# A mixer stage: turned context loaded, the gate product moved behind the context product, and two chains of layer-norm statistics interleaved

## What was changed

The context is loaded a second time, already turned (the host lays it out so for the cross-attention, too), two tiles at a time, and TensorE no longer transposes it; ScalarE's copy of the transposes is half as wide. The product of context and x swaps its operands. The untransposed context is waited for only where the mix product uses it (tile i rather than tile i+2). TensorE makes the gate logits after the context product rather than first in the step, and ScalarE copies them after the gelu. On VectorE, the statistics of chain 0 are spread between the adds and the norms, the add of chain 1 comes ahead of the norm of chain 1, and the statistics of chain 1 follow at the end.

```diff
--- before.py
+++ after.py
@@ -94,6 +94,12 @@
 
     g = t.c // 4
     return (g if t.static else t.j * 2 + g), g % 2, (g // 2 + 1 if t.static else t.j + (g // 2 + 1))
+
+
+def two(t):
+
+    g = t.c // 2
+    return (g if t.static else t.j * 4 + g), g % 2, (g // 2 + 1 if t.static else t.j * 2 + (g // 2 + 1))
 
 
 def skewed(eng, step, before, after, kind=Tile, peeled=4, pause=None):
@@ -1754,7 +1760,7 @@
             put(ts(offset, state[:, 0:1], v["rho"], None, ALU.mult))
 
 
-def memory_and_mixer(nc, stage, k, x_in, ctx_in, k_all, v_all, qt_all, eta_col, w_out_t, coef, offset, f, xs):
+def memory_and_mixer(nc, stage, k, x_in, ctx_in, turned_in, k_all, v_all, qt_all, eta_col, w_out_t, coef, offset, f, xs):
 
 
 
@@ -1764,7 +1770,6 @@
         sb, ps, sem = mk.sb, mk.ps, mk.sem
         coef_t = sb("coef_t", [P, 2, NT])
         mine = sb("mine", [P, 2, NT])
-        off_in = sb("off_in", [P, 2, NT])
         ones64 = sb("ones64", [P, F])
         off = sb("off", [P, NT])
         kc_bd = sb("kc_bd", [P, 2, 2, F])
@@ -1773,9 +1778,11 @@
         mem = sb("mem", [P, 2, D])
         read = sb("read", [P, 2, P])
         xm = sb("xm", [P, 4, D])
-        xct = sb("xct", [P, 2, 2, P])
+        ct = sb("ct", [P, 2, 2, P])
+        xt = sb("xt", [P, 2, P])
         g_bd = sb("g_bd", [P, 2, 2, S])
         r = [sb(f"r{n}", [P, 2, D]) for n in range(2)]
+        off_in = r[0][:, 0, :].rearrange("p (b n) -> p b n", b=2)
         stats = [sb(f"stats{n}", [P, 6]) for n in range(2)]
         mv = [sb(f"mv{n}", [P, 2, 2]) for n in range(2)]
         ve = [sb(f"ve{n}", [P, 2, 1]) for n in range(2)]
@@ -1793,7 +1800,9 @@
         passed_dve, passed_pe, passed_pool = sem("passed_dve"), sem("passed_pe"), sem("passed_pool")
         x_loaded = [sem(f"x_loaded{i}") for i in range(2)]
         c_loaded = [sem(f"c_loaded{i}") for i in range(2)]
+        ct_loaded = [sem(f"ct_loaded{i}") for i in range(2)]
         stored = [sem(f"stored{i}") for i in range(2)]
+        ct_v = turned_in.rearrange("(g n) p t -> g p n t", n=2)
         x_v, c_v = (t.rearrange("(g n p) d -> g p n d", p=P, n=4) for t in (x_in, ctx_in))
         middle, begin = HALF, HALF + 3
         block = mk.block()
@@ -1817,6 +1826,12 @@
                     if t.after(8):
                         sp.wait_ge(summed[0], t.count(less=5))
                     sp.dma_start(x[:, slot, :, :], x_v[n]).then_inc(x_loaded[slot], 16)
+                t = i + 6
+                if t.exists() and t.c % 2 == 0:
+                    n, slot, uses = two(t)
+                    if t.after(4):
+                        sp.wait_ge(h_ready, t.count(less=3))
+                    sp.dma_start(ct[:, slot, :, :], ct_v[n]).then_inc(ct_loaded[slot], 16)
                 t = i + 4
                 if t.exists() and t.c % 4 == 0:
                     n, slot, uses = four(t)
@@ -1886,10 +1901,6 @@
                 if i.static and i.c == begin + 4:
                     pe.wait_ge(f.counts_read, 1)
                 spin()
-                t = i + -3
-                if t.exists():
-                    pe.wait_ge(f.yt_copied, t.count())
-                    nc.tensor.matmul(gate_ps[:, 384:392], yt[:, t.slot(2), :], f.w_gate[:, :], start=True, stop=True).then_inc(f.logits_ready, 1)
                 t = i + 3
                 if t.exists():
                     pe.wait_ge(read_copied, t.count())
@@ -1898,10 +1909,17 @@
                     nc.tensor.matmul(out_ps[:, 0:D], read[:, t.slot(2), :], w_out_t, start=True, stop=True).then_inc(out_ready, 1)
                 t = i + 1
                 if t.exists():
+                    n, slot, uses = two(t)
+                    if t.c % 2 == 0:
+                        pe.wait_ge(ct_loaded[slot], uses * 16)
                     pe.wait_ge(turn_copied, t.count())
                     if t.after(1):
                         pe.wait_ge(g_ready, t.count(less=1))
-                    nc.tensor.matmul(h_ps[:, 0:P], xct[:, t.slot(2), 1, :], xct[:, t.slot(2), 0, :], start=True, stop=True).then_inc(h_ready, 1)
+                    nc.tensor.matmul(h_ps[:, 0:P], ct[:, slot, t.c % 2, :], xt[:, t.slot(2), :], start=True, stop=True).then_inc(h_ready, 1)
+                t = i + -3
+                if t.exists():
+                    pe.wait_ge(f.yt_copied, t.count())
+                    nc.tensor.matmul(gate_ps[:, 384:392], yt[:, t.slot(2), :], f.w_gate[:, :], start=True, stop=True).then_inc(f.logits_ready, 1)
                 t = i + 5
                 if t.exists():
                     s2 = t.slot(2)
@@ -1913,6 +1931,8 @@
                 t = i
                 if t.exists():
                     n, slot, uses = four(t)
+                    if t.c % 4 == 0:
+                        pe.wait_ge(c_loaded[slot], uses * 16)
                     pe.wait_ge(g_ready, t.count())
                     if t.after(1):
                         pe.wait_ge(summed[1], t.count(less=1))
@@ -1928,13 +1948,9 @@
                 spin()
                 t = i + 2
                 if t.exists():
-                    n, slot, uses = four(t)
-                    if t.c % 4 == 0:
-                        pe.wait_ge(c_loaded[slot], uses * 16)
                     pe.wait_ge(normed[0], t.count())
                     if t.after(1):
                         pe.wait_ge(turn_copied, t.count(less=1))
-                    nc.tensor.transpose(turn_ps[:, P:2 * P], c[:, slot, t.c % 4, :], k["ident"][:, :])
                     nc.tensor.transpose(turn_ps[:, 0:P], xm[:, t.slot(4), :], k["ident"][:, :]).then_inc(turned, 1)
                 t = i + -2
                 if t.exists():
@@ -1961,10 +1977,6 @@
             act.wait_ge(setup_copied, 2)
 
             def step(i):
-                t = i + -3
-                if t.exists():
-                    act.wait_ge(f.logits_ready, t.count())
-                    act.copy(f.logit[:, bass.ds(t.n, 1), :].rearrange("p a e -> p (a e)"), gate_ps[:, 384:392]).then_inc(f.logits_copied, 1)
                 t = i + 1
                 if t.exists():
                     act.wait_ge(h_ready, t.count())
@@ -1974,6 +1986,10 @@
                         rows = slice(b * S, (b + 1) * S)
                         ge = act.activation(g_bd[rows, t.slot(2), b, :], h_ps[rows, rows], ACT.Gelu_apprx_tanh)
                     ge.then_inc(g_ready, 1)
+                t = i + -3
+                if t.exists():
+                    act.wait_ge(f.logits_ready, t.count())
+                    act.copy(f.logit[:, bass.ds(t.n, 1), :].rearrange("p a e -> p (a e)"), gate_ps[:, 384:392]).then_inc(f.logits_copied, 1)
                 t = i + 5
                 if t.exists():
                     act.wait_ge(m_ready, t.count())
@@ -1992,7 +2008,7 @@
                     act.wait_ge(turned, t.count())
                     if t.after(2):
                         act.wait_ge(h_ready, t.count(less=2))
-                    act.copy(xct[:, t.slot(2), :, :], turn_ps[:, 0:2 * P].rearrange("p (a n) -> p a n", a=2)).then_inc(turn_copied, 1)
+                    act.copy(xt[:, t.slot(2), :], turn_ps[:, 0:P]).then_inc(turn_copied, 1)
                 t = i + -2
                 if t.exists():
                     act.wait_ge(f.yt_ready, t.count())
@@ -2058,6 +2074,11 @@
                     f.keep_counts(dve, counts, 0)
                     routing.append(f.place(dve, 0))
                 first, second = i + 3, i
+
+                def part(n, t, which):
+                    if t.exists():
+                        statistics(n, t, which)
+
                 if first.exists():
                     dve.wait_ge(out_ready, first.count())
                     n, slot, uses = four(first)
@@ -2068,6 +2089,12 @@
                     if t.after(4):
                         dve.wait_ge(summed[1], t.count(less=4))
                     norm(0, t, xm[:, t.slot(4), :])
+                part(0, first, 0)
+                pull(2)
+                if second.exists():
+                    dve.wait_ge(mix_ready, second.count())
+                    add(1, second, xm[:, second.slot(4), :], mix_ps[:, 0:D])
+                part(0, first, 1)
                 t = i + -1
                 if t.exists():
                     n, slot, uses = four(t)
@@ -2075,14 +2102,12 @@
                         dve.wait_ge(stored[slot], (uses - 1) * 16)
                         dve.wait_ge(f.yt_ready, t.count(less=5))
                     norm(1, t, y[:, slot, t.c % 4, :])
-                if second.exists():
-                    dve.wait_ge(mix_ready, second.count())
-                    add(1, second, xm[:, second.slot(4), :], mix_ps[:, 0:D])
-                for part in range(3):
-                    pull(2)
-                    for n, t in enumerate((first, second)):
-                        if t.exists():
-                            statistics(n, t, part)
+                part(0, first, 2)
+                part(1, second, 0)
+                pull(2)
+                part(1, second, 1)
+                pull(2)
+                part(1, second, 2)
 
```

(2 more changed lines are left out.)

## The computation

```python
# memory: M is the state after all 64 steps, q the queries of the 64 tokens
mem_out = jnp.einsum('btf,bfd->btd', q, M)
out = jnp.einsum('btd,ed->bte', mem_out, Wout)
output = x + out                       # the caller adds x once more
...
def _L1_xattn_ref(x, w1, w2):          # called with (x, ctx_1024, ctx_1024)
    h = jnp.einsum('eth,efh->etf', x, w1)
    g = jax.nn.gelu(h, approximate=True)
    return jnp.einsum('etf,efh->eth', g, w2)
...
logits = xt @ Wr + br                  # top-1 gate of the experts
...
x = _layernorm(x + _L1_attn_ref(x, ...), axis=-1)
x = _layernorm(x + _L1_xattn_ref(x, ctx_1024, ctx_1024), axis=-1)
x = _layernorm(x + _L1_ffn_ref(x, ...), axis=-1)
```

## The kernel as it stood

| | before |
|---|---|
| median of 3 runs | 1880.19 us |
| profiled execution, its own time | 1873.94 us |
| its span | 1872.1 us |
| busy: TensorE / VectorE / ScalarE / GpSimd | 1328.5 / 1304.2 / 1105.9 / 1091.0 us |
| GpSimd roots of the mixer, 128 | 69.1 us, 553 ns each |
| bytes moved | 151.97 MB |

### One profiled run, no edit

How to read it: one execution, slowest core, us unless ns; L and a number is a source line. 1 busy time by engine, 2 the same in 40 slices (tenths; PEclk the granted TensorE clock), 3 DMA queues, 4 the chain that set the end, 5 groups by cost and what they waited for, 6 DMA issues and landing times. The chain is left out here.

```text
span 1872.1 us, 59729 instructions
## 1 busy us (share of the span) xinstructions
PE 1328.5 (71%) x18195; PEld 1072.5 (57%) x18196; DVE 1304.2 (70%) x4877; ACT 1105.9 (59%) x3183; POOL 1091.0 (58%) x1562
## 2 busy tenths in 40 slices
PE   6999995988878865999850899800002887859991
PEld 4667674666666655999850577600001665649991
DVE  5999996677788765445634566568886677755575
ACT  4677773677767754777652455545454565536674
POOL 3777776233225785777774344338973454877663
PEclk9999998899999987999975899955555998979995
DMA  2444443311112222333535254500000421323344
GB/s 77 111 115 106 115 112 85 106 50 50 51 43 61 83 70 68 91 97 98 157 105 160 56 109 91 90 11 1 1 1 18 165 67 52 89 71 87 89 117 121
DMA packets 201591, 151.97 MB, mean 81 GB/s; under 512 B 20586, under 2 KB 188906, under 8 KB 201066
## 3 DMA queue, kind: packets, MB, share of 16 engines
q1 hardware_dynamic: 188130, 122.73, 25.2%
q0 software_dynamic: 13312, 27.49, 4.5%
HBM read 76.14 MB, written 65.14 MB: 75 GB/s over the span
## 5 line engine op out<-in xcount | busy, mean ns | idle before, releaser
L1100 POOL DMA_INDIRECT expert_outputs<-ffn_run_y_all,ffn_run_ids x224 | 219.1, 978 | 87.0 <-issue 46.1
L1130 PE MATMUL ffn_run_up_ps<-ffn_run_xt,ffn_run_w_now 128*128 128x128 f32 x1792 | 249.7, 284 | 26.4 <-ACT ffn_run_w_now L1167 13.2
L1130 PEld LDWEIGHTS ffn_run_up_ps<-ffn_run_xt,ffn_run_w_now 128*128 128x128 f32 x1792 | 224.8, 197 | 38.4 <-ACT ffn_run_xt L1166 28.2
L848 POOL DMA_INDIRECT tokens_by_expert<-ffn_x_all,ffn_dest x192 | 190.4, 992 | 53.4 <-issue 49.5
L402 POOL TENSOR_TENSOR cross_k_ex<-cross_kt,k_pack 128x256 f32<-128x256 f32 x128 | 76.6, 620 | 194.7 <-ACT cross_kt L601 194.5
L1139 PE MATMUL ffn_run_y_ps<-ffn_weights,ffn_run_h 128*128 x1216 | 173.7, 277 | 0.7 <-DVE ffn_run_y_all L1275 0.5
L1876 PE MATMUL mixer_m_ps<-mixer_mine,mem_state_coef 128*64 128x64 f32 x4 | 0.5, 334 | 226.8 <-DVE mixer_off_in L2013 226.8
L1139 PEld LDWEIGHTS ffn_run_y_ps<-ffn_weights,ffn_run_h 128*128 128x128 f32 x1216 | 155.2, 194 | 1.1 <-issue 1.1
L1167 ACT COPY ffn_run_w_now<-ffn_weights 128x512 f32 x224 | 139.4, 622 | 0.0
L1621 POOL TENSOR_TENSOR recur_prod<-ffn_weights,recur_cv 128x124 f32<-128x124 f32 (+46 forms) x62 | 95.3, 1537 | 67.0 <-DVE recur_cv L1709 64.4
L1258 DVE TENSOR_TENSOR ffn_run_h<-ffn_run_up_ps,ffn_run_act 128x256 f32<-128x256 f32 x144 | 61.0, 423 | 99.8 <-ACT ffn_run_act L1174 79.7
(11 more groups left out here) (333 smaller groups left out, 4608.3 us busy)
## 6 DMA issues: line engine op xcount, KB each, us to landing
ffn_run_x<-tokens_by_expert SPq DMA_DIRECT2D x56, 260.0 KB
tokens_by_expert<-fill_zeros SPq DMA_DIRECT2D x32, 292.5 KB, 2.9
ffn_run_yg<-expert_outputs SPq DMA_DIRECT2D x16, 512.0 KB, 4.2
memory_rows<-products_row SPq DMA_DIRECT2D x15, 390.0 KB, 10.1
ffn_weights<-memory_rows SPq DMA_DIRECT2D x15, 390.0 KB
tokens_by_expert<-fill_zeros SPq DMA_DIRECT2D x32, 162.5 KB, 2.6
ffn_weights<-in_pack_ffn SPq DMA_DIRECT2D x1, 4112.0 KB, 14.4
self_turned<-in_x_turned SPq DMA_DIRECT2D x64, 64.0 KB, 1.8
```

The costliest lines, as they stand in the source:

```text
L848: pool.indirect_dma_start(xs[h], bass.IndirectOffsetOnAxis(ap=self.dest[:, r, t:t + 1], axis=0), self.x_all[:, t, :], None)\
L1100: pool.indirect_dma_start(ys, bass.IndirectOffsetOnAxis(ap=ids[:, t:t + 1], axis=0), y_all[:, t, :], None)\
L1130: mm = nc.tensor.matmul(up_ps[t.slot(2)][:, c * P:(c + 1) * P], w_now[:, t.slot(2), c * P:(c + 1) * P], xt[:, t.slot(2), :], start=True, s ...
```

## A guess before measuring

The prediction took the TensorE-ScalarE round trip, with a second loop nearly as long, to bound the 2.67 us mixer steps. Context wait 4 plus steps 12 made 16 us saved, hence 1864 us, range 1854 to 1874.

## Timing with the edit

Faster: a run takes 1.3% less time than it did.

The changed kernel takes 1856.35 us (median of 6 runs, 1853.62 to 1859.96) where the kernel before takes 1880.09 us (1879.31 to 1886.00): ratio 0.9868, interval 0.9851 to 0.9885, 23.7 us faster. Its profiled execution took 1857.03 us, with a span of 1855.3 us.

What follows compares the result with a forecast made beforehand.

Steps and rivals of the forecast that it cites:

- the round trip of TensorE and ScalarE: Mixer steps until the first routing: said to bound the 2.67 us step; the change takes about 0.5 us out of it.
- a second loop: Mixer step: the pair of roots begins only when both variances are there, 1.16 us idle, and lasts 1.06 us.
- The new step: Plain mixer step after the change: VectorE's 2.0 us plus perhaps 0.3, estimated 2.3 to 2.35 us, 0.33 less.
- The context wait: Mixer, the 4.18 us wait for context behind the expert weights: shrinks, context being wanted two steps later, giving 4 us.
- Routing and scatters: Later mixer steps: routing is VectorE's own; once scattering starts, GpSimd alone repeats every 2.73 us and nothing is gained.
- 12 for the steps: Mixer, some 35 steps other than the context wait: 0.33 us less each, 12 us in all.
- The strongest way to the other side: Mixer: VectorE's step stretches to 2.8 us, 0.13 us over some 40 steps, ending near 1885 us; slower given 0.05.

## Afterwards

### Why the prediction was right in its direction, and too small

**The main cause.** Plain mixer steps fell from 2.67 to 2.21 us because two loops, both near 2.67 us, were shortened together until VectorE's own work was left: over 40 us of the changed kernel it waits for no other engine, and TensorE, close behind, waits for VectorE's norm of x in 16 of 18 steps. With VectorE's old order put back in the changed kernel the steps took 2.61 us and the kernel 1874.6 us; with the gate product put back first they took 2.46 us and it 1866.2 us; with the context transposed on TensorE as before, 2.34 us and 1869.3 us, the rest of that loss being waits for the context. VectorE's order alone, added to the kernel before, left the steps at 2.67 us and the kernel at 1875.9 us against 1879.0. The changed kernel takes 1856.4 us. In the mixer's tiles it is 19.2 and 23.7 us shorter than in two traces of the kernel before, and 23.7 us by the timed medians.

**The bound, read rightly.** The prediction named the round trip of TensorE and ScalarE, led by the gate product's wait for the copy of the turned y, and a second loop through the pair of late roots that is nearly as long. Both were shown, each by undoing what shortens it in the changed kernel: the first loop alone made steps of 2.46 us there, the second alone 2.61 us.

**The new step, a size that was off.** The prediction expected steps of 2.3 to 2.35 us, because VectorE would come close to the bound with 2.0 us of work and 0.3 us of newly exposed latency in the second chain. That VectorE sets the step is borne out by its waits, none of them for another engine. Both terms were somewhat too large: it is busy 34.41 of 40 us in 18 steps, 1.91 us a step, and the exposed wait is 2.8 us in 17 steps, 0.16 each. The first 10 tiles and the 27 plain ones together gave 3.7 and 11.2 us, 14.9 where 12 were forecast.

**The context wait, the step that failed.** The prediction had the 4.18 us wait for the context behind the expert weights shrink by 4 us, as the context is wanted two steps later. It grew to 9.84 us, and tiles 10 to 12 took 3.6 us more. The load's other end was missed: the new load of turned context waits for a free slot, in the same queue and ahead of the 4.6 MB of weights, so that these were issued at 1463.76 us and not at 1453.99, and the context behind them at 1474.67 and not at 1465.38. Of these 9.8 us, 3 lie ahead of the mixer; counted from its first readout copy the weights were 6.8 us later. From the weights' issue to the product that wanted the context it was 19.0 us before and 18.4 us after, so the time of issue decides. What the first tiles had gained went into the longer wait: up to tile 12 both kernels take about the same time, 35.4 and 35.3 us. With the weights issued seven steps earlier the wait was gone and the kernel took 1845.0 us, 11.4 less.

The Trainium skill, page "DMA: Bandwidth & Descriptors", section "Queues, rings and completion order", says that each DMA engine takes the descriptors of a ring in order. The trace agrees: the two loads of weights had landed 13.2 and 14.7 us after their issues, at about 1477 and 1479 us, and the product waiting for the 0.26 MB of context issued behind them started at 1482.14 us.

**Routing and scatters, expected to give nothing.** For the scatter stretch the forecast was that GpSimd alone repeats every 2.73 us. The steps after do take 2.73 us, but before, TensorE also waited for the context in three of them, 3.4 us in all; with the context wanted later these waits are gone, and the stretch went from 43.2 to 40.3 us. The routing was called VectorE's own, but VectorE stood idle in it for 6.7 of 36 us, 2.5 of them ahead of the norm of x for roots that it had asked for late; after, it is idle for 2.6 of 30.5 us and never for such a root. The stretch went from 35.6 to 30.6 us; with VectorE's old order in the changed kernel it took 37.0 us, and with the new order alone in the kernel before 32.8 us, so most of this gain goes with VectorE's order. TensorE's granted clock, 0.86 in this stretch before and 1.00 after, is not the cause: with the weights issued early it was 0.89, and the stretch took 30.9 us.

**The sum.** Forecast: 4 for the context wait and 12 for the steps, 16 us. In the first trace of before against the one after: 14.9 for the steps, minus 3.6 for the context wait, 5.0 for the routing, 2.9 for the scatters, 19.2 us. The range of 1854 to 1874 us holds 1856.35, in part by luck: a loss was taken for a gain, two gains were left out, and these errors went against each other.

**The strongest way to the other side** was that the second chain's latencies and its add, which waits for a later context product, stretch VectorE's step to 2.8 us. The steps became shorter, not longer. The add waited for that product for 1.2 us in 60, and the latency was half of what had been allowed.

**Open.** The turned context and the later wait for the plain one were only taken back together, so their 13 us are not split; the recurring context waits in that kernel (6.8 us in 60, none in the changed one) suggest that a good part is the later wait, which is not shown by a run. Those waits come in part from VectorE's new order: that order alone in the kernel before, with steps of 2.67 us as ever, raised them from 0.5 to 4.1 us in 60. Neither the gate product's new place nor the turned context was tried alone in the kernel before. That VectorE rather than TensorE sets the new step is read from the waits of one stretch, and no run shortened either by itself. The 6 us by which the first profiled run of the kernel before lies under its median lie partly in stages ahead of the mixer and were not traced to a cause.

### What to carry to other kernels

Before a change to one wait in a pipelined loop, measure every loop that closes in about one period: with two near 2.67 us, shortening only one of them left steps of 2.46 to 2.67 us, and shortening both gave 2.21 us. Then ask of each engine whether it ever waits for another one: TensorE, marked busy for 39.68 of 40 us, still waited for VectorE, and VectorE, at 34.41, waited for none. When a load is added to a queue, ask not only when its data are wanted but what it holds up: a small load that waits for a free slot put off the 4.6 MB of weights behind it by 6.8 us of the stage's own time, and the wait for the context behind those grew from 4.18 to 9.84 us. Issuing the weights ahead of it took the whole wait away and was worth 11.4 us. When an engine's order changes, ask too which store waits for it and which loads stand behind that store: VectorE's new order alone came with 4.1 us of context waits in 60 where there had been 0.5.

### What the runs showed of the hardware that was not expected

Issuing a transfer took SyncE 7.12 us for a turned context load 3.7 us behind the expert weights, and 2.43 us for the next one, where such a load is otherwise issued in 0.37 to 0.51 us (with the weights early, also). It was the issuing instruction itself that took so long, and the context load behind it was issued that much later. Two traces of the same kernel differed by 13 us in their span, 8.1 us of it ahead of the stage that was being studied.
